# Causal attention's entrance by batches, the scan's gate in one stage, and four fused norms on ScalarE

## The chip, the cores and the metric

The kernel runs on one core of a Trainium2 chip. The metric is device time in microseconds, the median of three runs: 2338.32 us (2337.72 to 2340.63). A profile is one further execution, recorded by the hardware profiler; it took 2338.98 us. The engines are TensorE (PE in the profile; its weight loads are PEld), VectorE (DVE), ScalarE (ACT), GpSimd (POOL) and SyncE (SP), which here issues transfers; "SPq" and "ACTq" are transfers as issued by those queues.

## The reference

A row of X has 128 features; there are 2 batches of 1024 tokens, so 2048 rows. Twelve sublayers follow each other, each `x = x + c * f(norm(x))`. The change touches the following ones:

```python
def _layernorm(x, axis=-1, eps=1e-05):
    m = jnp.mean(x, axis=axis, keepdims=True)
    v = jnp.var(x, axis=axis, keepdims=True)
    return (x - m) / jnp.sqrt(v + eps)

# L0_attn: a gated scan over the tokens, then
out = (out - mu) * jax.lax.rsqrt(var + EPS) * gamma + beta
out = out * jax.nn.silu(x @ Wg)
return out @ Wout

# L1_attn: two causal attentions over 16 heads of 8 features
qk = x @ W_attn + b_attn            # q and k; v is x itself
y = _causal_attn(q, k, v)
e = v[:, :, 1:, :] - y[:, :, :-1, :]
k2 = (x[:, :-1] @ W_k2 + b_k2)
y2 = _causal_attn(q[:, :, 1:, :], k2, e)
return proj(y) + proj(y2)
```

L1_ffn is a feed-forward of 8 experts of which each token takes one, L2_ffn divides its input by its root mean square, and L3_attn is a convolution that decays along the sequence ("resonator").

## The kernel before

The tokens lie in 16 tiles of 128 rows; `X` (rows), `xn` (normed rows) and `xnT` (normed and turned, features on partitions) stay on the chip throughout. Tiles go in four groups of four (`NCH`, `TPC`), so that a group of 512 columns fills a PSUM bank. The program is written out engine by engine: every sublayer is a `Stage` of one or more blocks, each block gives every engine its own instruction list, and semaphores order the engines among each other. Nothing reorders an engine's list. At the end of a stage all engines meet at a barrier, so that a stage begins when the last engine of the one before has finished.

**Fused norms.** `NextNorm` normalises the new rows of X inside the stage that makes them. For each group: VectorE counts (`bn_stats` for each tile, then `bn_aggr`), GpSimd makes the factor by two operations of four columns (an addition, then a power), VectorE subtracts the mean and multiplies (`apply`, one instruction a tile), TensorE turns the four tiles (`turn`), ScalarE stores them into `xnT` (`store`). VectorE's list runs one group behind: count g, then apply g - 1. The gate of the scan, the router's feed-forward (`moe_ffn`, run twice), `project_out` and `resonant_mixer` use it in this form; other stages use it too and stay as they are. For `again="rms"` (the second router stage) VectorE makes the factor from two roots.

**The scan and its gate.** `scan_over_tokens` leaves its result in `mixed`. A stage `normalise` then norms `mixed` with VectorE and GpSimd and multiplies by gamma and adds beta, each 512 wide on VectorE and each chained by a wait. `gate_and_project` follows as another stage: TensorE makes `xn @ Wg` tile by tile, ScalarE takes Silu, VectorE multiplies with `mixed`, TensorE turns the product, ScalarE stores it, TensorE multiplies by Wout, VectorE adds to X and the fused norm follows.

**The causal attention.** `project_and_split` makes q, k and k2 in 12 chunks of 512 columns, in the order q, k, k2, four chunks each. Each chunk is split into three bf16 parts: ScalarE writes the full value and the first part, VectorE the rest (three instructions). SP sends the parts to DRAM (`mix1_q` and so on) so that they come back as heads: `fetch_quad` loads four heads of q and k by 12 transfers into one of three sets. It sends all of q after four chunks, all of k after eight, waits for both, and fetches quad 0; ScalarE issues the six sends of k2 at its list's end. `causal_attention` then goes through 16 steps of one quad each (eight of the first attention over q and k, eight of the second over q and k2). Before a step's exponentials come its row maxima: scores on TensorE, maxima on VectorE, which are turned, sent by four small transfers of SP into two further rows of the q set, and subtracted by the matmul itself. SP's list at the start: quads 1 and 2, the maxima of step 0, then for each step the maxima of the next step and the quad three ahead.

## Time and profile before

| | us |
|---|---|
| median of 3 runs | 2338.32 |
| profiled execution | 2338.98 |
| its span | 2337.2 |
| PE busy | 2010.1 (86%) |
| DVE busy | 1582.2 (68%) |
| ACT busy | 1305.3 (56%) |
| POOL busy | 490.2 (21%) |

The mean granted clock of TensorE is 0.927 of full speed, 1.00 being 2.4 GHz and 0.50 being 1.2 GHz. The span is the time from the first to the last instruction; the rest of the execution lies around it. Busy shares are averages over some twenty stages with different limits. A row of a timeline begins with the start and the duration in us; a bracket says how long the engine was idle ahead of it and what released it. What one stage costs is read from where its last instruction ends.

### The profile page before, as it was taken

The page shows a single profiled execution, that of the slowest core. Times are in us where ns is not written, and L with a number is a line of the kernel's source. Part 1 is how long each engine was busy: PE and PEld are TensorE (multiplying, and loading weights), DVE is VectorE, ACT ScalarE, POOL GpSimd, SP SyncE. Part 2 cuts the span into 40 slices and gives each one's busy share as a digit, 9 for nine tenths or more (in the row PEclk, how much of TensorE's full clock was granted, in tenths as well). Part 3 has the DMA queues.
Part 4 walks back from the last instruction along what each step waited for, and adds up shares of the span by engine and source line. Part 5 has one row for each costly group of instructions (what it writes and reads, how often), then busy time and mean ns, then how long its engine had stood idle before and what let it go on. Part 6 is the DMA issues. An engine that isn't in the chain of part 4 may idle for free. (4 is left out here: it accounts for less than half of the span.)

```text
span 2337.2 us, 38622 instructions
## 1 busy us (share of the span) xinstructions
PE 2010.1 (86%) x13837; PEld 1334.5 (57%) x13837; DVE 1582.2 (68%) x3143; ACT 1305.3 (56%) x2478; POOL 490.2 (21%) x555
## 2 busy tenths in 40 slices
PE   5766574899999983779999999999999987997999
PEld 3555461333333323656666666666666656987888
DVE  6796355888888833557777777777777766557545
ACT  5205242577777761456666666666666656443443
POOL 2001344111221213532222222222223202001000
PEclk8987686799999995879999999999999998998899
DMA  8000114011111001100000000000000004000000
GB/s 179 0 1 1 46 44 141 18 29 29 29 29 34 25 3 45 45 19 3 6 5 5 6 6 8 5 5 5 5 6 8 3 1 127 1 1 1 1 1 19
DMA packets 74089, 55.25 MB, mean 24 GB/s; under 512 B 24591, under 2 KB 65615, under 8 KB 73775
## 3 DMA queue, kind: packets, MB, share of 16 engines
q1 hardware_dynamic: 70542, 46.08, 7.5%
q0 software_dynamic: 2496, 5.13, 0.7%
q8 instruction: 114, 1.87, 0.3%
q10 hardware_dynamic: 864, 1.57, 0.2%
q14 instruction: 73, 0.60, 0.1%
HBM read 37.51 MB, written 13.93 MB: 22 GB/s over the span
## 5 line engine op out<-in xcount | busy, mean ns | idle before, releaser
L2233 DVE CUSTOM_DVE_ANT_0 mix_h_weights<-mix_h_p_s,mix_h_bias 128x1024 f32<-128x1024 f32 x256 | 313.2, 1224 | 223.1 <-PE mix_h_p_s L2065 172.2
L1739 ACT ACTIVATE mix_a_e<-mix_a_p_e 128x512 f32<-128x512 f32 (+3 forms) x768 | 328.2, 499 | 131.2 <-PE mix_a_p_e L1691 125.3
L2180 ACT ACTIVATE mix_h_weights<-mix_h_weights,mix_h_neg_max 128x1024 f32<-128x1024 f32 x256 | 294.8, 1152 | 93.2 <-DVE mix_h_neg_max L2233 93.0
L2065 PE MATMUL mix_h_p_s<-mix_h_k,mix_h_q 128*128 128x512 f32 x1024 | 332.9, 447 | 3.0 <-POOL mix_h_k L2009 3.0
L1767 DVE TENSOR_REDUCE mix_a_part_max<-mix_a_p_s 128x2 f32<-128x1024 f32 (+1 forms) x256 | 282.8, 1153 | 24.2 <-PE mix_a_p_s L1667 15.1
L2065 PEld LDWEIGHTS mix_h_p_s<-mix_h_k,mix_h_q 128*128 128x128 f32 x1024 | 180.8, 189 | 152.5 <-issue 128.2
L2076 PE MATMUL mix_h_p_t<-ident,mix_h_weights 128*128 128x128 f32 x2048 | 265.6, 273 | 0.3 <-DVE mix_h_turned L2242 0.3
L2076 PEld LDWEIGHTS mix_h_p_t<-ident,mix_h_weights 128*128 128x128 f32 x2048 | 239.0, 140 | 35.8 <-issue 0.8
L2093 PE MATMUL mix_h_p_y<-mix_h_turned,mix_h_V 128*64 128x512 f32 x1024 | 247.8, 605 | 0.0
L2172 ACT COPY mix_h_turned<-mix_h_p_t 128x512 f32<-128x512 f32 x256 | 149.8, 585 | 168.8 <-PE mix_h_p_t L2076 167.3
L1691 PE MATMUL mix_a_p_e<-mix_qs,mix_ks 50*128 50x512 bf16 (+3 forms) x768 | 186.2, 331 | 16.3 <-ACT mix_a_e L1739 10.6
L2001 POOL TENSOR_SCALAR mix_h_bias<-dist 128x1920 f32<-128x1920 f32 x32 | 161.5, 5047 | 108.1 <-DVE mix_h_neg_max L2233 103.4
L1667 PE MATMUL mix_a_p_s<-mix_ks,mix_qs 48*128 48x512 bf16 (+3 forms) x768 | 144.2, 344 | 41.2 <-DMA mix_ks<-mix_k 18.5
L2242 DVE COPY mix_h_turned<-mix_h_p_t 128x512 f32<-128x512 f32 x256 | 175.7, 686 | 2.0 <-PE mix_h_p_t L2076 2.0
L1705 PE MATMUL mix_a_p_y<-mix_a_e,mix_V 128*9 128x512 f32 (+3 forms) x1536 | 161.2, 492 | 4.9 <-ACT mix_a_y L1745 1.8
L1624 POOL TENSOR_SCALAR_AFFINE_SELECT mix_a_e<-mix_a_e 128x512 f32<-128x512 f32 x128 | 81.2, 634 | 374.7 <-ACT mix_a_e L1739 374.7
L2009 POOL CAST mix_h_k<-mix_h_k 64x512 fp32r<-64x512 f32 x64 | 38.9, 608 | 528.5 <-ACT mix_h_k L2158 528.3
L1691 PEld LDWEIGHTS mix_a_p_e<-mix_qs,mix_ks 50*128 50x128 bf16 x768 | 54.6, 94 | 140.5 <-ACT mix_a_e L1739 131.0
L2093 PEld LDWEIGHTS mix_h_p_y<-mix_h_turned,mix_h_V 128*64 128x64 f32 x1024 | 62.2, 136 | 95.0 <-issue 94.9
L1667 PEld LDWEIGHTS mix_a_p_s<-mix_ks,mix_qs 48*128 48x128 bf16 x768 | 42.5, 95 | 121.4 <-DVE mix_a_part_max L1767 58.6
L1764 DVE TENSOR_REDUCE mix_a_part_max<-mix_a_p_s 128x4 f32<-128x512 f32 (+1 forms) x64 | 61.0, 959 | 34.4 <-PE mix_a_p_s L1673 33.8
L1673 PE MATMUL mix_a_p_s<-mix_masks,mix_halves 64*128 64x128 bf16 x1024 | 79.2, 226 | 0.0
(583 smaller groups left out, 3595.8 us busy)
## 6 DMA issues: line engine op xcount, KB each, us to landing
ffn_raw<-in_L_ffn_W_dram SPq DMA_DIRECT2D x8, 512.0 KB, 7.2
mix_qs<-mix_q SPq DMA_DIRECT2D x32, 96.0 KB
mix_ks<-mix_k SPq DMA_DIRECT2D x32, 96.0 KB
mix_qs<-mix_q SPq DMA_DIRECT2D x32, 64.0 KB
mix_ks<-mix_k SPq DMA_DIRECT2D x32, 64.0 KB
ffn_wo<-in_L_attn_Wo_dram SPq DMA_DIRECT2D x64, 32.0 KB, 1.9
ffn_wg<-in_L_ffn_Wg_dram SPq DMA_DIRECT2D x4, 512.0 KB, 8.7
ffn_wu<-in_L_ffn_Wu_dram SPq DMA_DIRECT2D x4, 512.0 KB, 8.1
```

Of the source, the lines that this page charges most:

```text
L1667: mm = pe.matmul(slot[:, i, at:at + w], q[rows, n, j, g * P:(g + 1) * P], k_[rows, n, j, c * CH:c * CH + w], start=True, stop=False, skip_ ...
L1691: pe.matmul(p_e[at % 3][:, 0:w], k_[rows, n, j // 2, kt * P:(kt + 1) * P], q[rows, n, j // 2, q0:q0 + w], start=True, stop=True).then_inc( ...
L1705: mm = pe.matmul(p_y[32 * j:32 * j + VW, q0 - qc * CH:q0 - qc * CH + w], V[m // QUADS][:, unit + j, kt, :], e[:, (m * NG + n) % 3, j, 0:w] ...
L1739: act.activation(e[:, (m * NG + n) % 3, j % 2 * 2 + j // 2, 0:w], p_e[at % 3][:, 0:w], ACT.Exp).then_inc(e_done, 1)
L1767: ins = dve.tensor_reduce(part_max[:, :, pair, at], slot[:, :, 0:w], AX, ALU.max, negate=True)
L2001: pool.tensor_scalar(bias[u % 2][:, :], dist[:, :], float(np.float32(2.0 ** (-8.0 / (AH - u % AH)))), None, ALU.mult).then_inc(bias_ready, 1)
L2065: mm = pe.matmul(slot[:, keys], q1[u % 2][:, queries], k[u % 2][:, keys], start=(part == 0), stop=stop, skip_group_check=True)
L2076: mm = pe.transpose(p_t[j // TPC][:, j % TPC * P:(j % TPC + 1) * P], weights[g % 3][:, j * P:(j + 1) * P], C.ident[:, :])
L2093: mm = pe.matmul(p_y[half * AD:(half + 1) * AD, :], V[u // HC % 2][:, u % HC, j, :], turned[c][:, j, :], start=(pair == 0), stop=(pair == ...
L2180: act.activation(weights[g % 3][:, :], weights[g % 3][:, :], ACT.Exp, bias=neg_max[:, g % 4:g % 4 + 1], scale=-1.0, accum_out=sums[u % 2][ ...
L2233: dve.tensor_tensor_reduce(weights[g % 3][:, :], p_s[t % 2][:, :], bias[u % 2][:, at:at + SEQ], 1.0, 3.0e38, ALU.add, ALU.min, neg_max[:, ...
L2242: dve.tensor_copy(turned[t // TPC][:, TPC:TPB, at:at + P], p_t[1][:, :].rearrange("p (t a) -> p t a", a=P)).then_inc(t_second, 1)
```

## The change

Three things are rewritten, and nothing of the arithmetic's result.

**Gate.** `normalise` on `mixed` goes. The gate stage holds two `NextNorm`s: `read` norms `mixed` in place by groups and its `store` applies gamma and beta as per-feature columns (scale and bias of one ScalarE activation) while it writes the turned read; `norm` is the one for the next sublayer. The gate is made in turned form (`gateT`, four matmuls 512 wide with Wg as weights), and the product with it is taken on the turned read, so that the product needs no turning. gamma and beta come as two more columns, loaded in the first stage, in place of two broadcast loads of 64 KB.

VectorE's list in the gate of the scan, before (from the end of the norm stage on; `gated` is the product, `p_proj` the projection):

```order
L171 TENSOR_TENSOR mix_mixed<-mix_mixed,ffn_gamma 128x512
L172 TENSOR_TENSOR mix_mixed<-mix_mixed,ffn_beta 128x512
L960 TENSOR_TENSOR gate_gated<-gate_gate,mix_mixed 128x512 x2
L968 TENSOR_TENSOR X<-X,gate_p_proj 128x512
L229 BN_STATS gate_n_stats<-X 128x6 x4
L236 BN_AGGR gate_n_moments<-gate_n_stats 128x2 x4
```

The same engine there now, a stretch from the read's second norm on (`r` is the read's norm, `n` the next sublayer's):

```order
L314 TENSOR_SCALAR mix_mixed<-mix_mixed,gate_r_moments,gate_r_factor 128x128 x4
L999 TENSOR_TENSOR gate_readT<-gate_readT,gate_gateT 128x512
L233 BN_STATS gate_r_stats<-mix_mixed 128x6 x4
L240 BN_AGGR gate_r_moments<-gate_r_stats 128x2 x4
L314 TENSOR_SCALAR mix_mixed<-mix_mixed,gate_r_moments,gate_r_factor 128x128 x4
L999 TENSOR_TENSOR gate_readT<-gate_readT,gate_gateT 128x512
L314 TENSOR_SCALAR mix_mixed<-mix_mixed,gate_r_moments,gate_r_factor 128x128 x4
L1004 TENSOR_TENSOR X<-X,gate_p_proj 128x512
L233 BN_STATS gate_n_stats<-X 128x6 x4
L240 BN_AGGR gate_n_moments<-gate_n_stats 128x2 x4
```

The passes by gamma and beta are gone, and the products stand between the read's norms and the additions; the next sublayer's norm on VectorE comes once, at the end, for the last group.

**Entrance of the attention.** The chunks go q and k of batch 0, q and k of batch 1, then k2. Each of q, k, k2 has its own place for the parts. SP sends batch 0, fetches quad 0, then sends batch 1; k2 goes out in the attention.

SP's list from the first send on, before (`mix_outer` and `mix_both` hold parts; `mix_q`, `mix_k` are DRAM, `mix_qs`, `mix_ks` the sets; the fetch has six more rows like the last six):

```order
L1441 DMA mix_q<-mix_outer 16x8x1024 x6
L1441 DMA mix_k<-mix_both 16x8x1024 x6
L1371 DMA mix_qs<-mix_q 24x1x2048
L1374 DMA mix_ks<-mix_k 24x2048
L1371 DMA mix_qs<-mix_q 16x1x2048
L1374 DMA mix_ks<-mix_k 16x2048
L1371 DMA mix_qs<-mix_q 8x2048
L1374 DMA mix_ks<-mix_k 8x2048
```

SP's list now, from the last row of quad 0's fetch to the end of that stage (the branches end a block; behind the second begins the attention):

```order
L1427 DMA mix_ks<-mix_k 8x2048
L1457 DMA mix_q<-mix_both 16x8x1024 x3
L1457 DMA mix_k<-mix_splits 16x8x1024 x3
L1484 UNCONDITIONAL_BRANCH
L1647 UNCONDITIONAL_BRANCH
```

And a little later, from the last four transfers of quad 2 on (`max_rows` are the row maxima, those of step 1 here; those of step 0 stand ahead of quad 2):

```order
L1424 DMA mix_qs<-mix_q 16x1x2048
L1427 DMA mix_ks<-mix_k 16x2048
L1424 DMA mix_qs<-mix_q 8x2048
L1427 DMA mix_ks<-mix_k 8x2048
L1457 DMA mix_k<-mix_splits 16x8x1024 x6
L1654 DMA mix_qs<-mix_a_max_rows 1x16x128 x4
```

The fetch of quad 0 stands behind three sends each of q and k instead of six, and the six sends of k2 stand on SP between quad 2 and the second maxima instead of on ScalarE.

**Norms.** With `by_scalar`, ScalarE norms groups 0 to 2 (one activation a tile with factor and offset as columns), and VectorE the last group. GpSimd makes the offset, minus mean times factor, by two more operations of four columns (in the "rms" form VectorE does, in `join`).

ScalarE's list at the end of the first router stage, before:

```order
L1246 ISA
L1246 COPY moe_a_w_0<-moe_W1T 128x512
L1255 ACTIVATE moe_a_hidden<-moe_a_whole 128x512 x2
L291 COPY xnT<-moe_a_p_weights 128x512 x4
L1122 UNCONDITIONAL_BRANCH
```

And now:

```order
L1303 ACTIVATE moe_a_hidden<-moe_a_whole 128x512 x2
L300 ACTIVATE xn<-X,moe_a_n_offset,moe_a_n_factor 128x128 x8
L337 COPY xnT<-moe_a_p_weights 128x512
L300 ACTIVATE xn<-X,moe_a_n_offset,moe_a_n_factor 128x128 x4
L337 COPY xnT<-moe_a_p_weights 128x512 x3
```

Twelve activations of one tile each stand among the four stores; VectorE's list there loses the norms of groups 0 to 2.

The core of the diff (its other hunks rename semaphores and pass arguments through):

```diff
@@ NextNorm
+    def finish(self, dve):
+        dve.wait_ge(self.scaled if self.again == "rms" else self.powered, NCH)
+        for k in range(TPC):
+            n = (NCH - 1) * TPC + k
+            ins = dve.tensor_scalar(self.xn[:, n, :], self.X[:, n, :], self.moments[:, n, 0:1], self.factor[:, NCH - 1, k:k + 1],
+                                    ALU.subtract, ALU.mult)
+        ins.then_inc(self.finished, 1)
+
+    def apply_scalar(self, act, g):
+        act.wait_ge(self.scaled, g + 1)
+        for k in range(TPC):
+            n = g * TPC + k
+            ins = act.activation(self.xn[:, n, :], self.X[:, n, :], ACT.Identity, bias=self.offset[:, g, k:k + 1],
+                                 scale=self.factor[:, g, k:k + 1])
+        ins.then_inc(self.normed, 1)
...
@@ factors (GpSimd), after the power
+                ins.then_inc(self.powered, 1)
+                if g == NCH - 1:
+                    return
+                pool.tensor_scalar(self.roots[:, g, 0, :], self.moments[:, g * TPC:(g + 1) * TPC, 0], -1.0, 0.0,
+                                   ALU.mult, ALU.add).then_inc(self.moved, 1)
...
+                pool.tensor_tensor(self.offset[:, g, :], self.roots[:, g, 0, :], self.factor[:, g, :], ALU.mult
+                                   ).then_inc(self.scaled, 1)
...
@@ gate_and_project, TensorE
+                for g in range(G):
                     if g >= 2:
+                        pe.wait_ge(gate_done, g - 1)
+                    pe.matmul(p_gate[:, g % 2, :], Wg[:, :], xnT[:, g * CH:(g + 1) * CH], start=True, stop=True
+                              ).then_inc(gate_ready, 1)
+                read.turn(pe, 0)
+                read.turn(pe, 1)
+                for g in range(G):
+                    project(g)
+                    if g + 2 < G:
+                        read.turn(pe, g + 2)
+                for g in range(G):
                     norm.turn(pe, g)
...
@@ project_and_split
+        ORDER = [(n, b * 2 + c) for b in range(BATCH) for n in range(2) for c in range(2)] + [(2, c) for c in range(NCH)]
...
                 for n, name in enumerate(("q", "k")):
-                    sp.wait_ge(split, NCH * (n + 1))
...
+                    sp.wait_ge(split, 2 * (n + 1))
+                    send_parts(sp, parts, splits, name, n, 0, sent)
                 sp.wait_ge(ones_set, 2)
-                for n in range(2):
-                    sp.wait_ge(sent[n], 16 * NP * BATCH)
+                sp.wait_ge(sent, 16 * NP * 2)
                 fetch_quad(sp, sets, 0)
+                sp.wait_ge(split, 6)
+                send_parts(sp, parts, splits, "q", 0, 1, sent)
+                sp.wait_ge(split, 8)
+                send_parts(sp, parts, splits, "k", 1, 1, late_sent)
+                sp.wait_ge(sent, 16 * NP * 3)
                 sp.wait_ge(shifted_ok, 64)
...
@@ causal_attention, SP
-                for m in range(1, SETS):
-                    fetch_quad(sp, sets, m)
+                fetch_quad(sp, sets, 1)
                 send(0)
+                fetch_quad(sp, sets, 2)
+                for b in range(BATCH):
+                    send_parts(sp, parts, splits, "k2", 2, b, k2_sent)
```

## Rows read from the trace of the kernel before

**Rows 1.** the page's head: the span and the number of instructions

```profile
span 2337.2 us, 38622 instructions
```

**Rows 2.** timeline, end of scan: start us, us, engine, line, operation, tiles [idle before <-releaser]

```profile
162.93 1.01 ACT L852 COPY mix_mixed<-scan_p_out 128x1024 f32<-128x1024 f32 x1 [35.23 <-PE scan_p_out L831]
...
164.72 1.64 DVE L150 BATCH_NORM_STATS2 mix_norm_stats<-mix_mixed 128x6 f32<-128x128 f32 x8 [3.94 <-PEq L54]
```

**Rows 3.** timeline, end of the gate stage

```profile
196.64 1.08 DVE L271 TENSOR_SCALAR xn<-X,gate_n_moments,gate_n_factor 128x128 f32<-128x128 f32 x4
...
197.64 0.68 DVE L968 TENSOR_TENSOR X<-X,gate_p_proj 128x512 f32<-128x512 f32 x1
...
197.78 0.66 PE L284 MATMUL gate_p_norm<-ident,xn 128*128 128x128 f32 x4 [0.43 <-DVE xn L271]
...
198.35 0.87 DVE L229 BATCH_NORM_STATS2 gate_n_stats<-X 128x6 f32<-128x128 f32 x4
...
199.26 0.38 DVE L236 BATCH_NORM_AGGREGATE gate_n_moments<-gate_n_stats 128x2 f32<-128x6 f32 x4
...
201.04 1.12 DVE L271 TENSOR_SCALAR xn<-X,gate_n_moments,gate_n_factor 128x128 f32<-128x128 f32 x4 [0.41 <-POOL gate_n_factor L258]
...
203.37 0.58 ACT L291 COPY xnT<-gate_p_norm 128x512 f32<-128x512 f32 x1 [0.98 <-PE gate_p_norm L284]
```

**Rows 4.** windows: length; PE, PEld, DVE, ACT, POOL busy; PEclk, DMA share, GB/s

```profile
164.00:166.00 2.00, 0.00 (x0) 0.00 (x0) 1.27 (x7) 0.00 (x0) 0.00 (x0) 1.00 0.00 0
168.00:170.00 2.00, 0.00 (x0) 0.00 (x0) 1.97 (x15) 0.00 (x0) 1.63 (x3) 0.50 0.00 0
463.00:465.00 2.00, 1.81 (x16) 0.46 (x16) 2.00 (x2) 1.41 (x6) 1.16 (x3) 1.00 0.13 51
```

**Rows 5.** timeline, entrance of the causal attention, several engines and the SP queue

```profile
363.05 2.28 PE L1457 MATMUL mix_proj_p<-xnT,mix_proj_W 128*128 128x512 f32 x4 [0.32 <-ACT mix_outer L1473]
...
367.03 1.41 DVE L1497 TENSOR_TENSOR mix_outer<-mix_proj_rest,mix_outer 128x512 bf16<-128x512 f32 x1
...
376.48 3.89 SPq L1441 DMA_DIRECT2D mix_k<-mix_both  x6
...
383.56 0.69 DVE L1497 TENSOR_TENSOR mix_outer<-mix_proj_rest,mix_outer 128x512 bf16<-128x512 f32 x1
...
383.67 0.79 SPq L1371 DMA_DIRECT2D mix_qs<-mix_q  x1
...
391.52 0.29 SPq L1374 DMA_DIRECT2D mix_ks<-mix_k  x1
...
392.79 0.71 SPq L1371 DMA_DIRECT2D mix_qs<-mix_q  x1
...
398.64 0.29 PE L1667 MATMUL mix_a_p_s<-mix_ks,mix_qs 48*128 48x128 bf16 x2 [18.46 <-DMA mix_ks<-mix_k]
...
423.30 29.93 SPq L1603 DMA_DIRECT2D mix_qs<-mix_a_max_rows  x8
```

**Rows 6.** timeline of the SP queue, a later quad's fetch, first and last issue

```profile
455.11 0.75 SPq L1371 DMA_DIRECT2D mix_qs<-mix_q  x1
...
460.94 0.29 SPq L1374 DMA_DIRECT2D mix_ks<-mix_k  x1
```

**Rows 7.** groups by line: names, shapes, count | busy us, mean ns | idle before

```profile
L293 ACT ACTIVATE xnT<-mix_p_norm,columns 128x512 f32<-128x512 f32 x4 | 3.1, 777 | 16.0 <-PE mix_p_norm L284 16.0
...
L2784 ACT ACTIVATE ffn3a_exp_gate<-ffn3a_exp_p_up,ffn_b_cols 128x128 f32<-128x128 f32 x32 | 10.0, 364 | 12.8 <-PE ffn3a_exp_p_up L2753 12.8
...
L656 POOL TENSOR_SCALAR ffn2a_root<-ffn2a_root 128x4 f32<-128x4 f32 x4 | 0.8, 196 | 0.3
```

**Rows 8.** timeline, end of project_out

```profile
875.24 1.03 POOL L258 TENSOR_TENSOR mix_out_n_factor<-mix_out_n_spread,neg_half 128x4 f32<-128x4 f32 x1
...
886.32 0.58 ACT L291 COPY xnT<-mix_out_p_norm 128x512 f32<-128x512 f32 x1 [0.94 <-PE mix_out_p_norm L284]
```

**Rows 9.** timeline of the SP queue in the first stage

```profile
12.19 0.43 SPq L335 DMA_DIRECT2D columns<-attn_last_conv_init_dram  x1
```

More of the change, by code:

```diff
@@ L280, in turn @@
     def turn(self, pe, g):
-        wait(pe, self.normed, g + 1)
+        if self.by_scalar and g == NCH - 1:
+            pe.wait_ge(self.finished, 1)
+        else:
+            wait(pe, self.normed, g + 1)
         wait(pe, self.stored, g + 1 - len(self.banks))
@@ L940, in _ @@
                     act.wait_ge(gate_ready, g + 1)
-                    act.activation(gate[:, g * TPC:(g + 1) * TPC, :],
-                                   p_gate[:, g % 2, :].rearrange("p (t d) -> p t d", d=D), ACT.Silu).then_inc(gate_done, 1)
-                    act.wait_ge(turned, g + 1)
-                    act.copy(gatedT[:, g * CH:(g + 1) * CH], p_turn[:, g % 2, :]).then_inc(turned_stored, 1)
-                    if g >= 2:
-                        norm.store(act, g - 2)
-                for g in (G - 2, G - 1):
-                    norm.store(act, g)
+                    act.activation(gateT[:, g * CH:(g + 1) * CH], p_gate[:, g % 2, :], ACT.Silu).then_inc(gate_done, 1)
+                for g in range(G):
+                    read.store(act, g)
+                for g in range(G):
+                    if g < G - 1:
+                        norm.apply_scalar(act, g)
+                    if g:
+                        norm.store(act, g - 1)
+                norm.store(act, G - 1)
             @block.gpsimd
             def _(pool):
+                for g in range(G):
+                    read.factors(pool, g)
                 for g in range(G):
@@ L971, in _ @@
                     norm.count_group(dve, g)
-                    if g:
-                        norm.apply_group(dve, g - 1)
-                norm.apply_group(dve, G - 1)
+                for g in range(G):
+                    read.count_group(dve, g)
+                    if g >= 1:
+                        read.apply_group(dve, g - 1)
+                    if g >= 2:
+                        gated(g - 2)
+                read.apply_group(dve, G - 1)
+                add(0)
+                gated(G - 2)
+                add(1)
+                gated(G - 1)
+                for g in range(2, G):
+                    add(g)
+                norm.finish(dve)
 NEXP = 8
@@ L1107, in moe_ffn @@
         numbers = ResonatorNumbers(C, S) if raw is None else None
-        norm, added = NextNorm(C, S, X, xn, xnT, [p_weights[:, k, :] for k in range(2)], again), S.sem("added")
+        norm, added = NextNorm(C, S, X, xn, xnT, [p_weights[:, k, :] for k in range(2)], again, by_scalar=True), S.sem("added")
         w1, w1_ready = [S.sb(f"w1_{k}", [P, DFF]) for k in range(2)], S.sem("w1_ready")
@@ L1462, in _ @@
                 act.wait_ge(biased, 1)
[L1463 to L1464 removed]
+                for i, (n, c) in enumerate(ORDER):
                     act.wait_ge(ready, i + 1)
@@ L1892, in _ @@
                 for g in range(G):
-                    norm.store(act, g)
+                    if g < G - 1:
+                        norm.apply_scalar(act, g)
+                    if g:
+                        norm.store(act, g - 1)
+                norm.store(act, G - 1)
 AH, AD = 16, 64
@@ L2318, in _ @@
                 for g in range(NCH):
-                    norm.store(act, g)
+                    if g < NCH - 1:
+                        norm.apply_scalar(act, g)
+                    if g:
+                        norm.store(act, g - 1)
+                norm.store(act, NCH - 1)
             @block.gpsimd
```

174 lines of the change are left out of this document (79 added, 95 removed).

## The prediction

> **What bounds the kernel now.** I read the page first: a span of 2337.2 us in a profiled execution of 2338.98 us [rows 1], 1.8 us being outside the span. The median of the runs shown is 2338.32, so a sum made against the profiled run lies 0.7 us high. The chain that ended last reaches back only into the last feed-forward, where nothing is changed, so I went by the timeline, stage by stage: all stages run one after another with a barrier between, and a stage that ends earlier moves all that follows. Three places are touched. In the gate of the scan the reader sees 40.0 us from the end of the scan (163.94) to the last store of the new rows (203.95) [rows 2, 3], with VectorE in nearly every step: a norm stage of its own, then gate, projection, addition and the next norm in a chain. At the entrance of the causal attention VectorE has its last split done at 384.25, SP issues the first quad until 391.81, the next stage begins at 392.79, and TensorE has no scores until that quad lands at 398.64 [rows 5]. At the end of four stages the norm of the new rows closes with VectorE waiting for GpSimd, 1.40 us from the last aggregation's end to the last norm [rows 3].
>
> **The gate of the scan.** One stage takes the place of two, so I lay VectorE's new order out with the old durations, from 164.72 [rows 2]. Start to start, a count of four tiles is 1.21 (198.35 to 199.56, by the statistics and the overlapped aggregation), four norms are 1.00 (196.64 to 197.64), and a 128x512 add is 0.71 (197.64 to 198.35) [rows 3]; the gate product has the same shape and takes the same price. The passes by gamma and beta and their chained waits go: ScalarE does them while it stores the turned read. New chain: four counts and four norms of the read (4 x 2.21), a first wait for GpSimd of 0.2 (1.40 after the first aggregation, less the second count), four products and four adds (8 x 0.71), four counts of the new rows (4 x 1.21): 164.72 + 8.84 + 0.2 + 5.68 + 4.84 = 184.28. Then the tail as it is now: 1.40 for GpSimd, and from the last norm's start to the end of its store 2.91 (201.04 to 203.95). End 188.6.
>
> What must hide: TensorE now does the four gate products of 512 columns first. Two of that shape take 2.28 at a granted clock near 1.0 [rows 5], so four take 4.6 from about 164.8, to 169.4; the first turned read takes 0.66 more [rows 3] and its store 0.78 [rows 7], to 170.9. VectorE wants it after three counts, two norms and the wait, at 170.55. That costs 0.3. Whether the clock holds: it was 1.00 in 164 to 166, with TensorE idle since the scan, and 0.50 in 168 to 170 [rows 4]; the products begin inside the first stretch. Forecast: end 188.9, gain 15.0. Bounds: at the low clock the four products take 9.1, the transposes 1.1, and VectorE waits 5.3 (gain 9.7); nothing waits and the tail's last transposes run at the high clock (0.66 for 1.1): 15.8.
>
> **The entrance.** The 12 splits stay on VectorE at the same cost, in the order q, k of batch 0, then of batch 1, then k2. The fourth ends at 368.44 [rows 5], and with it all of quad 0. Six sends of k took 7.2 us from issue to the next step (376.48 to 383.67); three, with half the bytes and the same latency, I put at 4.7, between 3.6 and 7.2. The fetch of quad 0 so begins at 373.2, not 383.67. Its issue takes 6.1 when nothing runs beside it (455.11 to 461.23), and 0.13 of the DMA engines were still busy with such a fetch at 463 to 465 [rows 4, 6], so it lands about 9.9 after it begins: 383.1. The three sends of q's second batch are issued from 379.3, behind the fetch in the same queue; SP must see them land. From their issue that is 384.0, from the fetch's end 387.8; I take 386.2. That is later than VectorE's end (384.25 or a little before). With 0.98 from SP's last issue to the next stage (391.81 to 392.79) and 0.2 to the first matmul, scores begin at 387.4, not 398.64: 11.2 gained, bounds 13.1 (VectorE's end decides) and 9.6 (387.8 decides). The k2 sends leave ScalarE's queue and go to SP behind quad 1, the first row maxima and quad 2: 12 issues at 6.1 and six at about 3.9 stand between the first and the second maxima. In the trace the sends of the first and the second maxima span 29.93 [rows 5], so the 10 us fit between them and nothing waits; quad 2 is scored after quad 1, and its fetch is as long before. The bias addition to X on GpSimd now lies fully beside the first reductions; these read PSUM, and I give it nothing.
>
> **The four norms.** In the router's stage (run twice), project_out and the resonator, VectorE normed groups 0 and 1 before the last aggregation: 2 x 1.00 [rows 3] go. ScalarE norms three groups: a 128-column activation with one column operand takes 0.36, 0.31 apart (10.0 over 32); a 512-wide one with two takes 0.78, a copy 0.58 [rows 3, 7], so a column is about 0.1 and a group of four I put at 1.55. GpSimd adds two operations of four columns, 0.20 each and a wait [rows 7], 0.45. With groups 1.92 apart on VectorE (0.71 + 1.21), ScalarE starts at 1.85, 3.77 and, after the first store, 5.9 past the first aggregation, so its third group is done at 7.45, its transposes at 8.6, the last group's at 9.7, the last store at 10.25. The old tail ended at 5.76 + 2.00 + 1.40 + 2.91 = 12.07. Gain 1.8 in the first router, 1.6 in the resonator (stores of 0.78), 1.6 in the second router, whose VectorE keeps three short instructions a group. In project_out TensorE turns group 0 ahead of the last projection: GpSimd 876.27 [rows 8] + 0.45, ScalarE 1.55, transposes 0.66, projection 1.1, to 880.0; then 0.71 + 1.21 + 1.40 + 2.91 gives 886.3 for 886.90 now: 0.6. Sum 5.6; bounds 8.0 (2.0 four times) and -10 (each activation as long as the 512-wide one, 0.78: the last store at 14.5).
>
> The Trainium skill (ScalarE: Activation LUTs, What ACT_TABLE_LOAD costs) gives 186 ns plus 0.833 ns a column, 93 ns for each column operand and 93 ns of overlap; by that a group is an estimated 1.54 us, which the rows bear out for the shapes they have. Its Rules for kernel authors send add and mul to VectorE, not ScalarE; the trace agrees that VectorE is faster a group (1.00), and the second rival below is what it would mean.
>
> **Elsewhere.** Two more column loads stand on SP ahead of the blank rows in the first stage, 0.43 each and a gap [rows 9]: 0 to 0.95, I take 0.3, since SP ends that stage close to VectorE. Two broadcast loads go from a queue that nobody waits for.
>
> **Sum.** 15.0 + 11.2 + 5.6 - 0.3 = 31.5; 2338.98 - 31.5 = 2307.5, and 0.7 less against the median: 2306.8 us.
>
> **The rivals.** First, the entrance stays bound by DMA. Quad 0 took 14.97 us from first issue to first scores (383.67 to 398.64); if it does so again, sharing engines with q's and k's second batch, it lands at 388.2, q's sends 4.7 later, scores begin at 394.1 and 4.5 are gained: 2313.5. For it speaks that the fetch is slow with few engines busy (0.13), against it that the six k2 sends lay beside that fetch and now don't. Chance 0.10.
>
> Second, ScalarE becomes the tail of the norms: if a 128-column norm costs the 0.78 of the 512-wide row, four places lose 10 and the gate about 3 more: 15.0 - 3 + 11.2 - 10 - 0.3 = 12.9, 2325.4. Against it stands the 0.36 row. Chance 0.05.
>
> Third, the gate products run at the low clock and VectorE waits for the turned read: 5.3 less, 2312.1. For it: the clock does fall while TensorE idles after the scan [rows 4]. Chance 0.08.
>
> Fourth, slower than before: TensorE goes into the attention at the low level and stays there. In steady state it is busy 1.81 of 2 us at clock 1.00 [rows 4]; at half that clock 2 us of such work need 3.6, so every 10 us of the attention spent there cost some 8 more. From 39 us on that outweighs the gains; with 60 us it is 48, and 2306.8 + 48 = 2355. Against it: the attention reaches 1.00 now, from an entrance with the same idle TensorE. Chance 0.02.
>
> **How the numbers follow.** The forecast holds 0.75; its own terms at their bounds, without the 0.78 row, give 2338.3 - (15.8 + 13.1 + 8.0) = 2301 and, with the norms at 3, 2338.3 - (9.7 + 9.6 + 3 - 0.95) = 2317, rarely all at once. The range of 2301 to 2315 takes in the first and third rivals and leaves out the second and fourth. About 0.2% (4.7 us) is what a measurement tells from no change. Every case but the fourth lies over that on the faster side: faster 0.97, within 0.2% 0.01, slower 0.02.
>
> **What would show it.** In the profile after: one stage from the scan's end to the next feed-forward, ending near 189, VectorE idle under 1 us in it but for the wait before the last norm; the first scores near 387 with no wait for a quad; the last stores of the norms 1.5 us after they would need no ScalarE. Wrong would be: TensorE clock 0.50 during the gate products; SP waiting for q's second batch beyond 388; 128-column norms over 0.5 us; a wait for maxima or a quad inside the steps of the attention, which the sum prices at nothing.

## The result and the profile after

The changed kernel takes 2307.44 us, the median of four runs (2304.35 to 2310.71), against 2338.51 us for the kernel before (2337.72 to 2340.63): a ratio of 0.9867, 95% interval 0.9852 to 0.9881. The forecast was 2306.8, its range 2301 to 2315. The profiled execution took 2308.84 us, 30.1 less than the one of before. The page's head and its busy times:

```profile
span 2307.1 us, 38592 instructions
PE 2009.4 (87%) x13813; PEld 1330.3 (58%) x13813; DVE 1562.5 (68%) x3079; ACT 1330.1 (58%) x2538; POOL 497.8 (22%) x583
```

These shares say little: TensorE is as busy as before, and all that was gained was time in which it waited. So the two traces are laid side by side by stages, each from the start of its first instruction to that of the next stage's:

| stage | before | after | gained |
|---|---|---|---|
| start of the program | 18.36 | 19.41 | -1.05 |
| norm and feed-forward 0 | 48.60 | 47.76 | 0.84 |
| scan | 97.76 | 96.69 | 1.07 |
| norm of the scan and gate | 40.01 | 24.83 | 15.18 |
| feed-forward 0, second | 37.72 | 37.52 | 0.20 |
| router 1 | 108.97 | 107.37 | 1.60 |
| causal attention, entrance and steps | 516.42 | 505.82 | 10.60 |
| project_out | 20.55 | 20.22 | 0.33 |
| router 2 | 110.64 | 110.66 | -0.02 |
| feed-forward 2, next attention, feed-forward 2 | 975.26 | 975.18 | 0.08 |
| feed-forward 3 | 173.90 | 172.66 | 1.24 |
| resonator | 18.98 | 17.29 | 1.69 |
| feed-forward 3, second, to the end | 170.03 | 171.69 | -1.66 |

The changed stages hold nearly all of it. The others differ by up to 1.7 us in both directions; the experiments show that these differences come and go without the change.

**The gate.** The timeline of the stage that now takes the place of two (start, duration, engine, line, tiles; in brackets the idle time ahead and its releaser):

```profile
163.90 0.87 DVE L233 BATCH_NORM_STATS2 gate_r_stats<-mix_mixed 128x6 f32<-128x128 f32 x4 [3.94 <-PEq L54]
163.90 3.89 PE L961 MATMUL gate_p_gate<-xnT,ffn_Wg 128*128 128x512 f32 x8 [1.84 <-PEq L54]
167.76 0.66 PE L330 MATMUL gate_p_read<-ident,mix_mixed 128*128 128x128 f32 x4
168.46 0.78 ACT L339 ACTIVATE gate_readT<-gate_p_read,columns 128x512 f32<-128x512 f32 x1
178.52 1.65 ACT L300 ACTIVATE xn<-X,gate_n_offset,gate_n_factor 128x128 f32<-128x128 f32 x4 [2.67 <-POOL gate_n_offset L273]
184.90 1.12 DVE L292 TENSOR_SCALAR xn<-X,gate_n_moments,gate_n_factor 128x128 f32<-128x128 f32 x4 [1.41 <-POOL gate_n_factor L262]
187.22 0.59 ACT L337 COPY xnT<-gate_p_norm 128x512 f32<-128x512 f32 x1 [0.62 <-PE gate_p_norm L330]
188.69 1.14 ACT L534 CAST ffn0b_xT_high<-xnT 128x512 fp32r<-128x512 f32 x2 [0.89 <-PEq L54]
```

The last store ends at 187.81, 23.9 after the first statistics; the same stretch of before was 39.2 [rows 2, 3]. The four gate products took 3.89 us and the first turned read stood ready before VectorE asked for it: VectorE's idle times in the stage are 0.24, 0.25 and the 1.41 ahead of the last norms. The windows of the stage (the eighth figure is the granted clock, PEclk):

```profile
163.90:166.00 2.10, 2.10 (x5) 0.84 (x6) 2.03 (x13) 1.95 (x3) 0.65 (x2) 1.00 0.00 0
166.00:168.00 2.00, 2.00 (x6) 0.72 (x6) 1.76 (x10) 1.26 (x3) 1.75 (x3) 1.00 0.00 0
180.00:188.00 8.00, 5.64 (x23) 4.04 (x22) 4.25 (x21) 5.57 (x13) 3.61 (x9) 0.50 0.00 0
```

The products ran at 1.00 throughout, where before the clock had fallen to 0.50 by 168 [rows 4]; of the windows shown, the stage's tail alone runs at 0.50.

**The entrance.** SP's issues, the end of VectorE's splits, and the first scores, which answer to [rows 5]:

```profile
333.58 0.34 SPq L1488 DMA_DIRECT2D mix_proj_W<-in_L_attn_W_attn_dram  x1
352.61 1.81 SPq L1457 DMA_DIRECT2D mix_k<-mix_splits  x3
356.96 0.79 SPq L1424 DMA_DIRECT2D mix_qs<-mix_q  x1
363.23 1.85 SPq L1457 DMA_DIRECT2D mix_q<-mix_both  x3
365.13 2.29 SPq L1457 DMA_DIRECT2D mix_k<-mix_splits  x3
366.20 0.69 DVE L1548 TENSOR_TENSOR mix_splits<-mix_proj_rest,mix_splits 128x512 bf16<-128x512 f32 x1
370.52 0.29 PE L1722 MATMUL mix_a_p_s<-mix_ks,mix_qs 48*128 48x128 bf16 x2 [9.43 <-PEq L54]
```

From the stage's start to the first scores are 36.94 us, 47.22 before: 10.3 gained. TensorE's wait ends with the barrier (PEq), not with a transfer as before; quad 0 is there. VectorE is done at 366.89, and the next stage begins 3.6 later. SP's list has its wait for q's second batch there; late_wait below shows what it is worth. From the first scores to project_out the attention took 468.9, before 469.2, so k2's sends among its steps, which the forecast priced at nothing, cost nothing that shows.

### The profile page after: what moved, and what is told of

Read it like the earlier page. It is cut to its first block and busy times, and to the rows that moved or that the text cites. A ratio compares the mean times of both kernels' runs of the same rounds, so it can differ in the third digit from the quotient of the medians.

```text
span 2307.1 us, 38592 instructions
## 1 busy us (share of the span) xinstructions
PE 2009.4 (87%) x13813; PEld 1330.3 (58%) x13813; DVE 1562.5 (68%) x3079; ACT 1330.1 (58%) x2538; POOL 497.8 (22%) x583
## 5 line engine op out<-in xcount | busy, mean ns | idle before, releaser
L1822 DVE TENSOR_REDUCE mix_a_part_max<-mix_a_p_s 128x2 f32<-128x1024 f32 (+1 forms) x256 | 282.6, 1152 | 23.9 <-PE mix_a_p_s L1722 15.1
```

The source lines that it names most:

```text
L1822: ins = dve.tensor_reduce(part_max[:, :, pair, at], slot[:, :, 0:w], AX, ALU.max, negate=True)
```

## The experiments

**One part at a time: gate_only, entrance_only, norms_only.** Each is the kernel before with one part of the change; the functions that carry it are those of the changed kernel.

```diff
 gate_only:      fetch_scan, ScanWeights, gated_scan_mixer, scan_over_tokens, gate_and_project, NextNorm, build_program   <- after
 entrance_only:  stacked_attention_mixer, send_parts, project_and_split, causal_attention   <- after
 norms_only:     NextNorm, moe_ffn, project_out, resonant_mixer   <- after
```

> Only the gate of the scan is changed (one stage, norms first, ScalarE norming the new rows); entrance and the four other norms are as before. Theory (the gains are local to their stages and add up): the trace of the whole change has the gate 24.83 us from start to the next stage's start, where before has 40.01: 15.2 less, 2323.3. Rival (the shorter stages around it, feed-forward 0.45 and scan 1.07, belong to the change too, for instance through the two transfers that the scan no longer waits for): 16.7 less, 2321.8. A second rival, that the transfer of two columns in the first stage costs the 1.05 by which that stage is longer: 14.1 less, 2324.4, and the first stage again begins its successor at 19.4 instead of 18.4.

> Only the entrance of the causal attention is changed. Theory (local and additive): projection stage 41.38 to 36.90 and attention up to the first scores 5.85 to 0.04, together 10.3 to 10.6: 2327.9. Rival (part of it came from the attention's steps, which also ran a little shorter): over 11.5, under 2327.0. In the trace the fourth split should end 19.0 after the stage's start, not the 17.0 that the prediction took from the trace of before, because GpSimd's two copies into V lie beside the fourth chunk now.

> Only the four norms (both router stages, project_out, resonator) are changed to ScalarE. The prediction's sum for them was 5.6: 2332.9. Theory after the trace of the whole change: the tails gained 0.94, 1.55, 0.07 and 1.71, together 4.3: 2334.2. Rival (the missing 1.3 us is scatter of one profile): 5.6 again, 2332.9. In the trace the first router's GpSimd operations of four columns that meet a 512-wide VectorE addition of two operands on chip should again take about 0.5, against 0.2 beside other work.

Measured: 2326.52 (ratio 0.9944, 0.9930 to 0.9958), 2324.54 (0.9950, 0.9936 to 0.9963) and 2335.79 (0.9987, 0.9975 to 0.9999), before being 2338.14. As differences of medians these are 11.6, 13.6 and 2.35, together 27.6, where the whole change has 31.1; each is a few us uncertain, so the traces decide. The gate is 24.83 long with the gate's change (gate_only) and 40.12 and 39.95 without it. From the entrance's start to the first scores are 34.93 with its change, 47.64 and 46.94 without. The resonator is 17.28 with the norms on ScalarE, 19.00 and 18.97 without. So stage by stage each part brings what it brings in the whole change, within the scatter of the entrance. What gate_only and norms_only lack lies in the attention's steps: from the first scores on they took 472.8 and 471.0 us there, before 469.2 (turn_after below says more). entrance_only's 2324.54 lies where its rival put it, but not for the rival's reason: its attention took 468.8, and the extra lies in the entrance. There the fourth split ended 17.0 after the stage's start, not 19.0 as expected; it ended at 19.0 in gate_only, with the old entrance. The unchanged stages settle the rest: the scan takes 96.69, 96.72 and 96.73 in these three traces, two of which have it next to the old gate; the first stage takes 18.91 with the two columns and 18.72 and 19.20 without. Neither the 1.07 nor the -1.05 of the table belongs to the change: both rivals of gate_only's expectation fall.

**VectorE norms in the gate: gate_dve.** The changed kernel, with VectorE norming all groups in the gate.

```diff
-        norm = NextNorm(..., by_scalar=True)        # gate
+        norm = NextNorm(...)
                 add(1)
+                norm.apply_group(dve, 0)
                 gated(G - 1)
                 for g in range(2, G):
                     add(g)
-                norm.finish(dve)
+                    norm.apply_group(dve, g - 1)
+                norm.apply_group(dve, G - 1)
```

> The whole change, but in the gate of the scan VectorE norms all four groups of the new rows (in the four other stages ScalarE still does). Theory (VectorE's list sets the gate's length): three groups of 1.1 come back, of which one lies in the 1.41 us that VectorE waits for GpSimd's last factor: the gate is 2.2 longer, 26.7 to 27.0 from its start to the next stage's, where it was 24.46 to 24.83. Rival (the tail of TensorE and ScalarE, the stores that stand behind three groups of ScalarE norms, sets it): under 1 us longer.

Measured: the gate takes 26.51 (from 161.94), between 1.7 and 2.05 more than in the traces of the changed gate (24.46 to 24.83), a little less than the 2.2 expected. (2309.27 in one execution.) Its last norm and the next stage's start:

```profile
184.66 1.11 DVE L314 TENSOR_SCALAR xn<-X,gate_n_moments,gate_n_factor 128x128 f32<-128x128 f32 x4 [0.41 <-POOL gate_n_factor L262]
188.45 1.14 ACT L534 CAST ffn0b_xT_high<-xnT 128x512 fp32r<-128x512 f32 x2 [0.89 <-PEq L54]
```

VectorE waits 0.41 for the last factor where it waited 1.41: one norm fits into that wait, as the theory said, and VectorE's list sets the stage. Of the 15.2 some 13 come from the order in one stage and 2 from ScalarE's norms. How the 13 divide between the eight passes by gamma and beta (0.69 each), the chained waits and the barrier, no run tells.

**What ends the entrance: late_wait.** q's second batch signals the attention stage.

```diff
-                send_parts(sp, parts, splits, "q", 0, 1, sent)
+                send_parts(sp, parts, splits, "q", 0, 1, late_sent)
-                sp.wait_ge(sent, 16 * NP * 3)
 ...
+                    if m == 0 and qc == 0:               # VectorE, ahead of the first division
+                        wait(dve, late_sent, 16 * NP * 2)
```

> The whole change, but SP does not wait in the projection stage for the second batch of q to land: its sends signal the attention stage, where SP waits for them ahead of quad 4 and VectorE ahead of the first division (which overwrites the buffer they read). Theory (SP's wait for these transfers ends the projection stage: it ended 2.6 us after VectorE's last split): the stage ends with VectorE and with SP's last issue, 0.6 after that split, about 2.0 us earlier: 2305.4. Rival (quad 0 lands no earlier than that wait ended, so that TensorE waits for the quad instead): under 0.5 less, 2307, with an idle time on TensorE's queue ahead of the first scores.

Measured: 2305.39 (0.9866, 0.9851 to 0.9881), which the times alone don't tell from the whole change. Its trace does:

```profile
360.17 2.19 SPq L1457 DMA_DIRECT2D mix_k<-mix_splits  x3
362.09 0.69 DVE L1547 TENSOR_TENSOR mix_splits<-mix_proj_rest,mix_splits 128x512 bf16<-128x512 f32 x1
363.58 0.29 PE L1721 MATMUL mix_a_p_s<-mix_ks,mix_qs 48*128 48x128 bf16 x2 [6.55 <-PEq L54]
```

From the end of SP's last issue to the first scores are 1.2 us, where the whole change has 3.1: the wait was worth 1.9, as the theory said, and quad 0 was there. The stage is 33.21 long, not 36.90; the other 1.8 are nearly all the fourth split's, which ended 17.3 after the stage's start instead of 19.0 and which this edit doesn't touch. That leads to the next run.

**Why the fourth split moves: v_late.** In the trace of the whole change three VectorE instructions of the third and fourth chunk are long, beside GpSimd's fill of V with ones and its two copies into V (1.38 each):

```profile
347.14 1.36 DVE L1547 CAST mix_splits<-mix_proj_rest 128x512 bf16<-128x512 f32 x1
348.08 2.77 POOL L1579 COPY mix_V<-xn 128x1024 f32<-128x1024 f32 x2
348.54 1.41 DVE L1548 TENSOR_TENSOR mix_splits<-mix_proj_rest,mix_splits 128x512 bf16<-128x512 f32 x1
349.87 1.52 DVE L1544 TENSOR_TENSOR mix_proj_rest<-mix_proj_full,mix_splits 128x512 f32<-128x512 f32 x1
```

Elsewhere these take 0.43, 0.69 and 0.68 to 0.78. The edit adds to late_wait:

```diff
-                for b in range(BATCH):                   # project_and_split, GpSimd
-                    pool.tensor_copy(V[0]...)
+                for b in range(BATCH):                   # causal_attention, GpSimd, behind the bias
+                    pool.tensor_copy(V[0]...).then_inc(v_copied, 1)
 ...
+                    if n == 0 and m == 0:                # TensorE, ahead of the first product with V
+                        wait(pe, v_copied, BATCH)
```

> The version with SP's wait taken out of the projection stage, and GpSimd's two copies into V moved from that stage into the attention stage, behind the two additions of the bias. Theory (a VectorE instruction with its operands on chip that meets one of these copies, 1.38 us each, lasts until the copy ends: 1.36 to 1.52 where it takes 0.43 to 0.78 elsewhere): no VectorE instruction of the projection stage is over 0.8; the fourth split ends 16.6 after the stage's start or earlier (17.3 and 19.0 in the two runs with the copies, 17.0 with the entrance alone); the stage is 31.5 to 32.3 from start to the next (33.21 without this edit). Rival (VectorE was slowed by something else, such as ScalarE writing the same buffers): the long instructions stay and so does the stage's length. First product with V must not wait: the copies are done some 15 us ahead of it.

Measured: the two long subtractions are gone, but the stage is 33.63, not shorter, and the time is 2304.28 (0.9845, 0.9819 to 0.9870). The three instructions there:

```profile
346.25 1.36 DVE L1546 CAST mix_splits<-mix_proj_rest 128x512 bf16<-128x512 f32 x1
347.64 0.69 DVE L1547 TENSOR_TENSOR mix_splits<-mix_proj_rest,mix_splits 128x512 bf16<-128x512 f32 x1
348.25 0.68 DVE L1543 TENSOR_TENSOR mix_proj_rest<-mix_proj_full,mix_splits 128x512 f32<-128x512 f32 x1
```

One long instruction stays: a cast of 1.36 while GpSimd sets V's ones, so "none over 0.8" was wrong. The fourth split ended 17.4 after the start, not 16.6. In the whole change, whose first split began as late (9.1 after the start) and whose cast met the fill as well, it ended at 19.0: the copies are worth 1.6. In late_wait it ended at 17.3 in spite of them, since the first split began 0.3 earlier and the fill stretched a cast to 0.67 only. VectorE ended 31.7 after the stage's start, 0.7 earlier than in late_wait, but now SP's list of issues ended the stage, 0.8 behind VectorE. The mechanism holds for the copies; that the fill holds a cast was unexpected, and no run without the fill tests it. The gain was taken up by the next limit. The first product with V did not wait for the copies.

**project_out's order: turn_after.** In the trace of the whole change:

```profile
848.36 1.65 ACT L300 ACTIVATE xn<-X,mix_out_n_offset,mix_out_n_factor 128x128 f32<-128x128 f32 x4 [1.62 <-POOL mix_out_n_offset L273]
850.06 0.66 PE L330 MATMUL mix_out_p_norm<-ident,xn 128*128 128x128 f32 x4 [3.05 <-ACT xn L300]
850.55 1.48 PE L1932 MATMUL mix_out_p_out<-mix_out_W,mix_out_totalT 128*128 128x128 f32 x8
852.07 0.69 DVE L1906 TENSOR_TENSOR X<-X,mix_out_p_out 128x512 f32<-128x512 f32 x1 [1.88 <-PE mix_out_p_out L1932]
857.81 0.59 ACT L337 COPY xnT<-mix_out_p_norm 128x512 f32<-128x512 f32 x1 [2.03 <-PE mix_out_p_norm L330]
```

TensorE idles 3.05 us ahead of turning group 0, and the last projection stands behind that turn, and VectorE 1.88 behind that.

```diff
                     mm.then_inc(ready, 1)
-                    if g >= 2:
-                        norm.turn(pe, g - 2)
-                for g in (G - 2, G - 1):
+                for g in range(G):
                     norm.turn(pe, g)
```

> The whole change, with one order altered in project_out: TensorE turns none of the new rows' groups before its last projection. Theory (the gain of 0.6 there came to 0.07 because TensorE stands at the turn of group 0, waiting for ScalarE's norms until 850.01, with the last projection behind it: the last addition starts 12.67 after the stage's start, where it could be 10.8): the last addition starts at 10.8 to 11.2 and the stage is 1.5 shorter, 18.7 from its start to the next stage's, where the whole change has 20.22; time 2305.9. Rival (ScalarE's three groups decide the stage's end): ScalarE's third group ends 14.59 after the stage's start with or without the edit, and the stage is under 0.5 shorter.

Measured: 2305.64 (0.9851, 0.9826 to 0.9876). The stage takes 18.53 instead of 20.22, 1.7 less; in its trace:

```profile
848.90 0.65 DVE L1906 TENSOR_TENSOR X<-X,mix_out_p_out 128x512 f32<-128x512 f32 x1
854.76 0.59 ACT L337 COPY xnT<-mix_out_p_norm 128x512 f32<-128x512 f32 x1 [0.27 <-PE mix_out_p_norm L330]
```

The last addition starts 10.86 after the stage's start (838.04), without a wait, as expected. The median is 1.8 below that of the whole change, within the scatter of both. In the trace the attention, which this edit doesn't touch, took 471.90 against 468.92. Windows near its end, 436 to 465 us into that stage, differ in the granted clock (eighth figure); the second row is the stretch at 0.50 within the first. The whole change:

```profile
806.48:835.48 29.00, 24.19 (x180) 6.31 (x176) 1.10 (x4) 22.77 (x58) 6.63 (x12) 0.94 0.00 1
813.50:816.90 3.40, 3.40 (x24) 1.05 (x16) 0.55 (x2) 1.82 (x6) 0.64 (x1) 0.50 0.00 0
```

This run:

```profile
802.14:831.14 29.00, 25.85 (x149) 5.71 (x149) 1.10 (x4) 20.46 (x49) 4.60 (x9) 0.71 0.00 1
806.90:823.90 17.00, 16.13 (x78) 3.60 (x78) 1.10 (x4) 10.92 (x26) 2.64 (x5) 0.50 0.00 1
```

The clock fell some 2 us sooner after the first scores and stayed at 0.50 for 17 us instead of 3.4. In gate_only it was there twice for some 7 us near that end, in norms_only once, and from the first scores on their attentions took 3.6 and 1.8 more than the one of before. So these lengths go with the time at 0.50; that the clock makes all of the 3 us is read from traces and was not tested.

**Why router 1 gained half: add_pieces.** In the whole change, additions to X of VectorE and the GpSimd operations beside them; first the router, where both operands lie in SBUF (the memory on the chip that holds the tiles), then project_out, where one comes from PSUM (the memory that TensorE writes to):

```profile
321.00 0.53 POOL L260 TENSOR_SCALAR moe_a_n_spread<-moe_a_n_moments 128x4 f32<-128x4 f32 x1 [6.41 <-DVE moe_a_n_moments L240]
322.72 0.66 DVE L1384 SCALAR_TENSOR_TENSOR X<-moe_a_y,X 128x512 f32<-128x512 f32 x1
322.99 0.45 POOL L273 TENSOR_TENSOR moe_a_n_offset<-moe_a_n_roots,moe_a_n_factor 128x4 f32<-128x4 f32 x1
323.47 1.65 ACT L300 ACTIVATE xn<-X,moe_a_n_offset,moe_a_n_factor 128x128 f32<-128x128 f32 x4 [12.37 <-POOL moe_a_n_offset L273]
324.61 0.66 DVE L1384 SCALAR_TENSOR_TENSOR X<-moe_a_y,X 128x512 f32<-128x512 f32 x1
324.78 0.54 POOL L269 TENSOR_SCALAR moe_a_n_roots<-moe_a_n_moments 128x4 f32<-128x4 f32 x1
846.32 0.65 DVE L1906 TENSOR_TENSOR X<-X,mix_out_p_out 128x512 f32<-128x512 f32 x1
846.49 0.20 POOL L260 TENSOR_SCALAR mix_out_n_spread<-mix_out_n_moments 128x4 f32<-128x4 f32 x1 [6.75 <-DVE mix_out_n_moments L240]
```

In the router GpSimd's operation ends each time 0.05 to 0.06 after VectorE's addition does; in project_out it takes its 0.20 beside it. norms_only repeats the three long operations: 0.53, 0.45 and 0.55. The edit makes four instructions of 128 columns of the addition:

```diff
-                    dve.scalar_tensor_tensor(out=X[:, t, :], in0=y[:, t, :], ...).then_inc(added, 1)
+                    for k in range(g * TPC, (g + 1) * TPC):
+                        ins = dve.scalar_tensor_tensor(out=X[:, k, :], in0=y[:, k, :], ...)
+                    ins.then_inc(added, 1)
```

> The whole change, with the router's addition to X as four instructions of 128 columns instead of one of 512. Theory (GpSimd's small operations that start beside VectorE's 512-wide addition of two operands on chip are held until it ends: 0.45 to 0.54 instead of 0.20): the pieces let them through, the first operation of a group takes 0.35 or less, and ScalarE's first norms start 4.2 instead of 4.58 after the first addition. Rival (they are slow because they are the first of their kind in the stage): still 0.53, 0.45 and 0.54 for the same three operations, and ScalarE starts at 4.6 or later, VectorE's pieces being some 0.25 longer in sum.

Measured, from its trace, with the two operations that answer to the first of a group and to 322.99:

```profile
322.58 0.33 POOL L260 TENSOR_SCALAR moe_a_n_spread<-moe_a_n_moments 128x4 f32<-128x4 f32 x1 [6.83 <-DVE moe_a_n_moments L240]
324.50 0.32 POOL L273 TENSOR_TENSOR moe_a_n_offset<-moe_a_n_roots,moe_a_n_factor 128x4 f32<-128x4 f32 x1
```

They take 0.33 and 0.32 instead of 0.53 and 0.45: it is the addition that holds them, not that they are the first. The third, 0.54 at 324.78, fell outside the additions here and took 0.19. But ScalarE starts 4.59 after the first addition, as before the edit: the pieces take 0.86 to 0.89 for 0.66 to 0.69 and so give the time back. (2310.31 in one execution.) The Trainium skill (SBUF — State Buffer, SBUF: two separate sides) says that VectorE and GpSimd share one pair of ports as a lock: a GpSimd operation, and a VectorE instruction in a two-port mode or, against a GpSimd operation that reads SBUF, one with two inputs there, contend for it, and the one that starts first holds it for its whole length while the other waits. These rows and those of v_late agree, in both directions. The prediction weighed no such hold, although [rows 5] show one: the subtraction at 367.03 took 1.41, the one at 383.56 took 0.69.

**All edits: best, after_again, best2.** best has late_wait, v_late and turn_after together, and VectorE norms the last two groups; best2 also moves the late sends:

```diff
-                if g == NCH - 1:                          # best: factors, finish, turn, apply_scalar
+                if g >= NCH - 2:
 ...
-                sp.wait_ge(split, 6); send_parts(... "q", 0, 1, late_sent)     # best2
-                sp.wait_ge(split, 8); send_parts(... "k", 1, 1, late_sent)
                 fetch_quad(sp, sets, 1)                   # causal_attention
+                send_parts(... "q", 0, 1, late_sent); send_parts(... "k", 1, 1, late_sent)
```

> All edits together: SP's wait and the copies into V out of the projection stage, project_out's turns behind its last projection, and VectorE, which idles 1.4 to 2.4 us ahead of the last group's factor, norms the last two groups instead of the last (gate, both routers, project_out, resonator). Theory: 1.9 + 1.2 + 1.5 from the first three, and from the two groups 0.2 in the first router, 0.4 in the resonator and as much in the gate: 5.5 less than the whole change, 2301.9. Rival (the second group on VectorE delays its last one, since the last factor comes while it still norms the group before): the stage of the resonator no shorter than 17.29, and 2303 or more.

> The whole change unaltered, so that the version with all edits is compared with it on one chip: 2307, since the median of its first four runs was 2307.44 (2304.35 to 2310.71). Every stage's length as in the first trace within its scatter; the entrance, whose length hung on where GpSimd's copies fell, may be up to 2 us shorter (35.5 to 37 us from the stage's start to the first scores).

> The version with all edits, and in addition the sends of the second batch of q and of k go from the projection stage's list on SP into the attention stage, behind quad 1's fetch, where SP waits for the maxima anyway. Theory (in the version before this one SP's list of issues ended the stage, 0.8 us behind VectorE's last split): the projection stage ends with VectorE, 32.6 from its start to the next stage's instead of 33.6 to 34.1; no wait for quad 0. The sum of the edits against the whole change is then 4 to 6: 2302. Rival (quad 0 is not there yet at that time): the stage is 1 us shorter and the first scores wait as much.

Measured: best 2305.76 (2297.84 to 2307.34; 0.9846, 0.9821 to 0.9871), the whole change again 2307.22 (2306.09 to 2307.53; 0.9859, 0.9838 to 0.9881), best2 2305.22 (2298.24 to 2305.99; 0.9848, 0.9829 to 0.9868). In the trace of best the edited stages are shorter than in after_again's: entrance 34.07 for 36.37, project_out 18.33 for 20.22, the routers 107.03 and 109.48 for 107.60 and 109.97, the resonator 16.95 for 17.28; the gate, 24.45 for 24.47, gained nothing, against the expected 0.4. That is 5.6 in sum, of which router 2's 0.49 lies ahead of its first addition, where no edit reaches. The times don't show that sum: 2301.9 was expected, the medians differ by 1.5 to 2 and the intervals overlap: best's profiled execution took 2298.08, but three of its five took 2305.76 to 2307.34. Over all, ten executions of best and best2 average 2303.3 and eight of the whole change 2307.3. They are probably some us faster; that they are isn't shown. In best2 the entrance is 33.12, not 32.6: VectorE's last split ended 32.4 after the stage's start, later than in v_late, and the stage ended 0.7 after it. Its last split and the first scores:

```profile
362.98 0.69 DVE L1551 TENSOR_TENSOR mix_splits<-mix_proj_rest,mix_splits 128x512 bf16<-128x512 f32 x1
364.96 0.28 PE L1728 MATMUL mix_a_p_s<-mix_ks,mix_qs 48*128 48x128 bf16 x2 [7.09 <-DMA mix_ks<-mix_k]
```

TensorE waits for quad 0 for half a microsecond after the barrier (364.42). The rival of that run holds for that part: of the nearly 1 us that the stage is shorter than in best, half is waited for here.

## Why the prediction was right

**Gate: 15.0 forecast, 15.2 to 15.6 measured.** The new list of VectorE, laid out with the old durations, was the right model; gate_dve shows that this list sets the stage. The forecast has the last count end 19.6 after the first statistics, and it ended 19.6 after them; the wait for GpSimd is 1.41 (1.40 forecast), and the tail 2.91, as forecast. The 0.3 for a wait on the turned read did not come, since the products took 3.89, not 4.6. The third rival (products at the low clock) is refuted by the windows. The gate's lower bound in the prediction, 9.7, counts that 0.3 twice; by the forecast's own terms it is 10.0.

**Entrance: 11.2 forecast, 10.3 in the trace shown.** Over the traces that have this entrance unaltered (36.94, 34.93, 35.57, 37.27, 37.21, 36.41) the mean is 36.4 to the first scores, over the three without it 47.3: 10.9. The right steps: three sends of k took 4.35 from issue to the fetch (forecast 4.7), the fetch's issue 6.2 (6.1), and SP's wait for q's second batch ended the stage, about 6.2 after its first issue (6.9). Not foreseen: the fourth split was put 17.0 after the stage's start, as in the trace of before; it came at 17.0 to 19.0, depending on when the first split began and which instructions met GpSimd's fill and copies. The first rival (bound by the fetch) was not there yet; in best2 quad 0 was ready 11.2 after its first issue, where the forecast had 9.9. Before it was ready 15.0 after, with k2's six sends beside it; no run moves these sends alone, so their part in the difference is not shown.

**Norms: 5.6 forecast, 4.2 measured, 4.5 with what lies behind project_out's last store.** From the first addition to the last store: router 1 gained 0.94 for 1.8, router 2 1.55 for 1.6, the resonator 1.71 for 1.6, and project_out next to nothing for 0.6 (its stage gained 0.33, nearly all of it behind the last store). Router 1 is where a term was missing: GpSimd's operations, held by VectorE's additions, lost 0.33 and 0.25 ahead of ScalarE's first norm, which began 2.57 after the end of the first aggregation, not 1.85. For router 2 the forecast laid out no list, so its hit shows little: VectorE's last factor there waits 1.48 for GpSimd's roots, 0.82 before, a wait that was not in the sum. In project_out the forecast had the right path, TensorE's turn of group 0 ahead of the last projection, and put the last addition 12.2 after the stage's start; it came at 12.7, with 1.65 for ScalarE's group and 1.48 for the projection, where 1.55 and 1.1 had been put. That order cost 1.7, as turn_after shows. ScalarE's group of four was put at 1.55 in all sums; the forecast's own rows (0.31 apart and 0.1 for a second column) give nearly 1.7, and 1.65 was measured. The prediction's estimate of 1.54 by the Trainium skill (ScalarE: Activation LUTs, What ACT_TABLE_LOAD costs) takes off an overlap for each of the four activations; four in a row have three, which makes it an estimated 1.64. The second rival (0.78 each) is refuted.

**Start: -0.3 forecast.** The trace shows -1.05, but 0.84 of it is the first weights' landing (7.79 for 6.95), and traces with and without the two columns overlap: 0, within 0.3.

**The fourth rival** (TensorE stays at the low clock in the attention) did not come: TensorE does go into the attention at 0.50, but the clock is 1.00 from 37 us into that stage, before from 40.

**The sum.** The parts measured add up to between 29.7 and 31.0, where 31.5 was forecast and the medians differ by 31.1. That the median came within 0.6 us of the forecast is partly luck, since four executions of the changed kernel spread over 6 us.

## What to carry over

When stages are separated by a barrier, write down the new list of the engine that is in nearly every step with the old durations, and then ask of each in-order list what stands behind each new wait: the missed 1.7 us in project_out were TensorE's last projection behind a turn that waited for ScalarE. Ask also what GpSimd does beside each VectorE instruction whose operands lie in SBUF. And after a wait is removed, name the next limit before counting the gain: in the entrance SP's wait, SP's list, VectorE and the quad's landing lie within 3 us of each other.

## What was not expected of the hardware

- VectorE and GpSimd hold each other up on operands in SBUF: 0.20 us operations took 0.45 to 0.54 beside a 512-wide addition of VectorE, and 0.43 to 0.78 us instructions 1.36 to 1.52 beside GpSimd's copies and a fill. Beside the additions of project_out and the resonator, which read PSUM, GpSimd's operations took their 0.20.
- A stage that nothing touched, the attention's steps, took 468.9 or 471.9 in traces of the same code, with the granted clock at 0.50 for 3.4 or 17 us in a window of 29 us near the end (mean 0.94 or 0.71). What picks the length stays open.
- Executions of best took 2298 or some 2306. Their mean granted clock was 0.935 and 0.936 in the two at 2298 and 0.930 to 0.932 in the others; but the whole change took 2306.04 at 0.936 and 2304.35 at 0.932. No trace of a slower one was kept, and it stays open.
